# A graph layer with linear attention on one NeuronCore: reordering the weight splits and the last pass, and moving every second high part from VectorE to ScalarE

## The chip, the cores and the metric

The kernel runs on one core of a Trainium2 chip. The core has a matrix engine (TensorE, PE in the rows; its weight loads are listed as PEld), three engines for elementwise work (VectorE or DVE, ScalarE or ACT, GpSimd or POOL) and a queue that issues transfers (SyncE, SP). Each engine takes its instructions in the order in which they are written, and the engines meet through semaphores only. The metric is the device time of one execution in microseconds. All times below are in microseconds unless marked ns.

## The reference

The layer has 1250 nodes of 1024 features and 20000 edges. It normalises the features, adds a graph convolution and a linear attention of the normalised features, and then adds a feed-forward block with quantised weights. The change concerns the attention alone:

```python
def _phi(x, rf, m):                                  # random features, m = 256
    norms_sq = jnp.sum(x * x, axis=-1, keepdims=True)
    proj = jnp.einsum('bhtd,md->bhtm', x, rf)
    scale = jnp.exp(-norms_sq * 0.5) / math.sqrt(m)
    return jnp.concatenate([jnp.cos(proj), jnp.sin(proj)], axis=-1) * scale
Q, K, V = (heads(wq), heads(wk), heads(wv))          # 16 heads of 64
Qf, Kf = _phi(Q, rf, m), _phi(K, rf, m)
KV = jnp.einsum('bhnd,bhnv->bhdv', Kf, V)
QKV = jnp.einsum('bhnd,bhdv->bhnv', Qf, KV)
Z = jnp.maximum(jnp.einsum('bhnd,bhd->bhn', Qf, jnp.sum(Kf, axis=2))[..., None], 1e-06)
out = (QKV / Z).transpose(0, 2, 1, 3).reshape(B, T, D)
return out @ wo.T
...
xn = _layernorm(x, axis=-1)
x = x + gnn(xn) + mix(xn)
x = x + ffn(_layernorm(x, axis=-1))
```

## The kernel before

Four functions follow one another: `node_stage` (normalisation and graph convolution), `attention_stage`, `output_stage` (projection with `wo`) and `feed_forward_stage`. In the attention stage every operand of an exact product is held as two parts, a high part rounded to the type fp32r and a low part that is the rest; a product is then three products (high by high, low by high, high by low). ScalarE usually makes a high part with a copy, and VectorE the low part with a subtraction. For the key features VectorE makes both: the cast at L1060 and the subtraction at L1062.

The stage runs in eight passes (`JP`), one for each pair of heads. The first seven are one hardware loop with the table `Q_PLAN`; the last stands apart, with the table `LAST_Q`. A pass has two phases.

The feature phase goes over `NT` = 10 tiles. For one tile TensorE makes the angles (`k_angles`, L1199), ScalarE rounds them (`rounded`, L883), VectorE takes the remainder (L1017) and its absolute value (L1020), ScalarE makes sine and cosine (L894, L895) into `kf`, and out of `kf` come the high part `kh` and the low part `kl`. Six products with the value matrix (L1222) add the tile to KV. There are two buffers of `kf`, `kh` and `kl`, so tiles 0, 2, 4, 6, 8 use the first ("even") and tiles 1, 3, 5, 7, 9 the second ("odd"). Between the tiles the table `K_PLAN` puts pieces of the pass's query projection (L1165) on TensorE, and ScalarE and VectorE read the finished columns (L848, L850, L965).

The second phase has seven steps. In steps 0 to 5 TensorE makes the query angles (L1241), and the same chain of ScalarE and VectorE makes the query features `qf`. What else stands in a step is the tables' to say: `out` is a product of features with KV (L1265) that reads the query features of the step; `d` is a piece of the division, where part 1 multiplies and takes the maximum (L1039, L1041), part 2 is the reciprocal (L1044) and part 3 multiplies twice (L1047, L1049); `p` is a piece of the key (1) or value (2) projection of the next pass, `v` scales, splits and stores its values, `n` makes norms; `w` splits a weight matrix (0 query, 1 key, 2 value) for a coming pass, with the high part on ScalarE (L824) and the low part on VectorE (L943); `k` makes the first two tiles' angles of the next pass; and `wo`, in the last pass, splits one eighth of the output weight (L834 on ScalarE, L953 on VectorE). At the end of the stage SyncE stores the last result from `ot`.

SyncE's loop loads the raw weights into `w_raw` as their buffers come free (after the low part of the split before). `AHEAD` gives by how many passes the loads and splits of a matrix run ahead, and TensorE waits for the low part by the same number. `raw_ready` (L682) holds ScalarE's split until the raw weights are there and TensorE has done the last product with the old parts. Before pass 0 the list `START` makes that pass's key and value projections, and then a second split of the key and value weights is made for pass 1.

## Time and profile before

| | |
|---|---|
| timed runs, median of 3 | 1574.14 (1573.93 to 1574.14) |
| profiled execution | 1573.5 |
| its span, first to last instruction | 1571.0 |
| mean granted TensorE clock | 0.934 of full |
| TensorE busy | 1376.9 (88%) |
| VectorE busy | 1064.2 (68%) |
| ScalarE busy | 711.7 (45%) |
| GpSimd busy | 149.0 (9%) |

The chances and terms of the prediction are made against the profiled execution; its time of 1573.5 is the span and 2.5 around it. In the rows below, `a_` stands ahead of every buffer of the attention stage: `a_psa` are the two banks that add up KV and take the output products, `a_psg` the three banks for projections, `a_psf` the three for angles.

### The profile page before, as it was taken

To read this page: it belongs to the slowest core of one execution; us is meant where nothing else is said; L and a number is where in the kernel's file an instruction comes from. 1 tells how busy PE (TensorE), PEld (TensorE's weight loads), DVE (VectorE), ACT (ScalarE), POOL (GpSimd) and SP (SyncE) were. 2 spreads that over 40 slices of the span, in tenths; PEclk is the share of its full clock that TensorE was granted. 3 is DMA by queue.
4 is the path that set the end of the run, shared out by engine and by line. 5 is a ranking of instruction groups with operands and counts; after the bars stand their busy time and mean duration, and the time that the engine had idled before them with its cause. 6 is when DMAs were issued, how large, how long until landed. Compare 5 with 4: busy or idle time off the path is not lost. (4 is left out here: it accounts for less than half of the span.)

```text
span 1571.0 us, 27163 instructions
## 1 busy us (share of the span) xinstructions
PE 1376.9 (88%) x8964; PEld 987.6 (63%) x8965; DVE 1064.2 (68%) x1842; ACT 711.7 (45%) x1104; POOL 149.0 (9%) x257
## 2 busy tenths in 40 slices
PE   1898988979999999999999999998759995789995
PEld 1676776766656666666666666675248874566672
DVE  5787777758667495684957849568765666665554
ACT  3333233245556456554555555545610006644553
POOL 4444443410000000000000000000010000000000
PEclk9999999989999999999999999999769997999997
DMA  4212113340010010000100001002153446222221
GB/s 142 88 67 101 61 63 137 111 152 28 1 43 14 13 43 0 27 30 5 51 0 27 30 9 48 0 27 71 42 177 122 159 158 233 92 83 60 70 85 53
DMA packets 50919, 106.84 MB, mean 68 GB/s; under 512 B 16615, under 2 KB 31207, under 8 KB 50502
## 3 DMA queue, kind: packets, MB, share of 16 engines
q1 hardware_dynamic: 50886, 106.43, 19.9%
q8 instruction: 17, 0.28, 0.1%
q14 instruction: 16, 0.13, 0.0%
HBM read 74.17 MB, written 32.25 MB: 68 GB/s over the span
## 5 line engine op out<-in xcount | busy, mean ns | idle before, releaser
L1165 PE MATMUL a_psg<-a_x,a_wt 128*128 128x500 f32 (+1 forms) x1728 | 385.4, 373 | 4.4 <-DVE a_x L993 3.3
L1165 PEld LDWEIGHTS a_psg<-a_x,a_wt 128*128 128x128 f32 x1728 | 299.5, 198 | 89.6 <-issue 35.9
L409 DVE TENSOR_SCALAR n_ohs<-n_iotas,n_edget 125x1256 bf16<-125x1256 int16 x236 | 130.8, 554 | 43.9 <-issue 28.8
L1017 DVE SCALAR_TENSOR_TENSOR a_r<-a_u,a_psf 125x512 f32<-125x512 f32 (+2 forms) x176 | 110.4, 627 | 62.5 <-ACT a_u L883 59.9
L883 ACT ACTIVATE a_u<-a_psf,a_cround 125x512 f32<-125x512 f32 (+2 forms) x176 | 107.1, 641 | 99.3 <-PE a_psf L1199 63.2
L894 ACT ACTIVATE a_qf<-a_r 125x512 f32<-125x512 f32 (+2 forms) x176 | 102.4, 582 | 59.5 <-DVE a_u L1020 59.3
L496 PE MATMUL n_psa<-n_ohd,n_ohs 125*128 125x75 bf16 x2320 | 104.8, 204 | 24.5 <-DVE n_ohd L412 18.4
L1516 PE MATMUL o_pso<-a_x,o_oh 128*125 128x512 f32 x480 | 119.5, 410 | 5.4 <-DVE o_oh L1434 5.4
L895 ACT ACTIVATE a_qf<-a_u,a_cquarter 125x512 f32<-125x512 f32 (+2 forms) x176 | 117.4, 667 | 0.0
L316 ACT ACTIVATE n_sums<-n_psa 125x375 f32<-125x375 f32 x100 | 43.0, 482 | 161.4 <-PE n_psa L502 148.2
L496 PEld LDWEIGHTS n_psa<-n_ohd,n_ohs 125*128 125x128 bf16 x2320 | 91.2, 101 | 33.1 <-DVE n_ohd L412 31.8
L1265 PE MATMUL a_psa<-a_qf,a_kv 128*64 128x500 f32 x480 | 109.1, 597 | 2.8 <-ACT a_qf L895 2.8
L1516 PEld LDWEIGHTS o_pso<-a_x,o_oh 128*125 128x125 f32 x480 | 92.3, 194 | 28.7 <-issue 5.5
L1062 DVE TENSOR_TENSOR a_kl<-a_qf,a_kh 125x1024 fp32r<-125x1024 f32 x80 | 98.0, 1225 | 2.8
L1962 PE MATMUL f_psa<-a_x 125*125 125x512 f32 x360 | 91.0, 403 | 6.0 <-DVE f_z L1870 6.0
L1222 PE MATMUL a_psa<-a_kh,a_vh 125*65 125x512 f32 x160 | 68.6, 429 | 28.4 <-DVE a_kl L1062 28.4
L412 DVE SCALAR_TENSOR_TENSOR n_ohd<-n_nodes,n_edget,n_wpart 125x75 bf16<-125x75 f32 x236 | 84.7, 359 | 7.8 <-POOL n_nodes L263 7.8
L943 DVE TENSOR_TENSOR a_wt<-a_wraw,a_wt 128x1024 fp32r<-128x1024 f32 x26 | 31.6, 1220 | 77.4 <-ACT a_wt L824 77.4
L1962 PEld LDWEIGHTS f_psa<-a_x 125*125 125x125 f32 x360 | 67.6, 189 | 23.1 <-issue 6.1
L1393 POOL MEMSET o_zero<- 1x125 bf16 x1 | 0.2, 194 | 821.1 <-POOLq L541 821.1
L477 PE MATMUL n_psy<-a_x 128*125 128x512 f32 x240 | 65.4, 419 | 10.8 <-DVE a_x L431 10.8
L1020 DVE TENSOR_SCALAR a_u<-a_r 125x512 int32<-125x512 int32 (+2 forms) x176 | 70.5, 400 | 6.1
(281 smaller groups left out, 2179.4 us busy)
## 6 DMA issues: line engine op xcount, KB each, us to landing
a_x<-at_scr SPq DMA_DIRECT2D x12, 625.0 KB, 8.8
at_scr<-n_at SPq DMA_DIRECT2D x50, 125.0 KB, 2.0
n_xin<-in_x_dram SPq DMA_DIRECT2D x12, 512.0 KB, 4.4
o_x<-in_x_dram SPq DMA_DIRECT2D x12, 512.0 KB, 3.9
a_x<-x_scr SPq DMA_DIRECT2D x12, 512.0 KB, 4.1
o_of<-o_scr SPq DMA_DIRECT2D x12, 500.0 KB, 5.8
y_scr<-n_y SPq DMA_DIRECT2D x10, 512.0 KB, 2.7
a_wraw<-in_wk_dram SPq DMA_DIRECT2D x10, 512.0 KB, 3.3
```

What stands on the lines that cost most here:

```text
L409: nc.vector.tensor_scalar(oh_s[par][:, h, :], iota_s[:, :], edge_t[:, 0, bass.ds(c, 1)], None, ALU.is_equal)
L412: nc.vector.scalar_tensor_tensor(out=oh_d[par][:, h, :].rearrange("p (m d) -> p m d", m=PARTS), in0=nodes[par][:, :, :], scalar=edge_t[:, ...
L496: ins = nc.tensor.matmul(ps_a[par][j // 5][:, (j % 5) * PARTS * WIN:(j % 5 + 1) * PARTS * WIN], oh_s[par][:, h, j * TR:j * TR + P], oh_d[p ...
L883: nc.scalar.activation(ub[n % 2][0:rows, 0:size], fea[unit(j, n) % 3][0:rows, 0:size], ACT.Identity, bias=c_round[0:rows, 0:1]).then_inc(s ...
L894: nc.scalar.activation(sin_out, rb[n % 2][0:rows, 0:size], ACT.Sin, scale=-TWO_PI)
L895: nc.scalar.activation(cos_out, ub[n % 2][0:rows, 0:size], ACT.Sin, bias=c_quarter[0:rows, 0:1], scale=-TWO_PI).then_inc(s_sc, 1)
L1017: nc.vector.scalar_tensor_tensor(out=r, in0=u, scalar=ROUND, in1=fea[unit(j, n) % 3][0:rows, 0:size], op0=ALU.subtract, op1=ALU.subtract). ...
L1062: nc.vector.tensor_tensor(kl[k][:, :, :], kf[k], kh[k][:, :, :].bitcast(F32), ALU.subtract).then_inc(s_kl, 1)
L1165: ins = nc.tensor.matmul(bank[:, 0:size], wt[:, m, pw, k, :], xa[:, px, k, o:o + size], start=(n == 0), stop=(n == MM - 1))
L1265: ins = nc.tensor.matmul(product_banks(j, c)[part][rows, :], kv[:, h, f, DH * part:DH * part + DH], qf[:, h, f, 0:size], start=(f == 0 and ...
L1516: ins = nc.tensor.matmul(ps_o[2 * s + b], oh[s][:, po, k, :], wt[:, pw, k, b * 512:(b + 1) * 512], start=(a == 0 and k == 0), stop=(a == 2 ...
L1962: ins = nc.tensor.matmul(ps_a[m][:, :], pa[s][:, j, :], py[:, j, m * 512:(m + 1) * 512], start=(a == 0 and j == 0), stop=(a == 2 and j == ...
```

## The change

Four things change.

The splits in the loop: the value split moves from the end of step 6 to the front of step 1 of the next pass (so it now splits for the pass that it stands in, and `AHEAD` for it is 1 and not 2), the query split from step 5 to the end of step 2; the key split stays at the end of step 3. `raw_ready` gives the value split a wait of its own, TensorE's wait for the low part keeps its number under the name `NEED`, and SyncE's loop loads in the order value, query, key.

The start: the second value split ahead of pass 0 and its load are gone, since step 1 of pass 0 makes it.

The high part of the odd tiles: ScalarE makes it with a copy right after the tile's sine and cosine, in front of the rounding of the next tile. It waits for its own cosine and for the feature product that last read the buffer, and signals with a semaphore of its own. VectorE waits for that in place of its cast.

The last pass: each of the eight `wo` splits and each part of the divisions has another place in `LAST_Q`; in steps 1 to 5 one split stands at the end, and the reciprocals of the first two column blocks move one step later.

```diff
--- before.py
+++ after.py
@@ -610,7 +610,8 @@
         s_sc = sem("a_sincos")
         s_vh = sem("a_v_high")
         s_vl = sem("a_v_low")
-        s_kh = sem("a_k_features_high")
+        s_kh = sem("a_k_features_high_even")
+        s_kho = sem("a_k_features_high_odd")
         s_kl = sem("a_k_features_low")
         s_kv = sem("a_kv_tile")
         s_kvc = sem("a_kv_copied")
@@ -645,20 +646,20 @@
 
         T_ALL = [("t", n) for n in range(3)]
         Q_PLAN = [[("p", 1, 0, 0, 12)],
-                  [("p", 1, 0, 12, MM), ("out", 0, 0), ("p", 1, 1, 0, 12)],
-                  [("p", 1, 1, 12, MM), ("out", 0, 1), ("d", 0, 1), ("d", 0, 2), ("p", 1, 2, 0, MM)],
+                  [("w", 2), ("p", 1, 0, 12, MM), ("out", 0, 0), ("p", 1, 1, 0, 12)],
+                  [("p", 1, 1, 12, MM), ("out", 0, 1), ("d", 0, 1), ("d", 0, 2), ("p", 1, 2, 0, MM), ("w", 0)],
                   [("d", 0, 3), ("n", 1), ("p", 2, 0, 0, 12), ("out", 1, 0), ("p", 2, 0, 12, MM), ("w", 1)],
                   [("p", 2, 1, 0, 12), ("v", 0), ("out", 1, 1), ("d", 1, 1), ("d", 1, 2), ("p", 2, 1, 12, MM)],
-                  [("d", 1, 3), ("p", 2, 2, 0, MM), ("v", 1), ("w", 0), ("out", 2, 0)],
-                  [("v", 2), ("out", 2, 1), ("d", 2, 1), ("k",), ("d", 2, 2), ("d", 2, 3), ("w", 2)]]
+                  [("d", 1, 3), ("p", 2, 2, 0, MM), ("v", 1), ("out", 2, 0)],
+                  [("v", 2), ("out", 2, 1), ("d", 2, 1), ("k",), ("d", 2, 2), ("d", 2, 3)]]
 
         LAST_Q = [[],
                   [("out", 0, 0), ("wo", 0)],
-                  [("out", 0, 1), ("d", 0, 1), ("d", 0, 2)],
-                  [("out", 1, 0), ("d", 0, 3), ("wo", 1), ("wo", 2)],
-                  [("out", 1, 1), ("d", 1, 1), ("d", 1, 2)],
-                  [("out", 2, 0), ("d", 1, 3), ("wo", 3), ("wo", 4)],
-                  [("out", 2, 1), ("d", 2, 1), ("d", 2, 2), ("d", 2, 3), ("wo", 5), ("wo", 6), ("wo", 7)]]
+                  [("out", 0, 1), ("d", 0, 1), ("wo", 1)],
+                  [("d", 0, 2), ("out", 1, 0), ("wo", 2)],
+                  [("d", 0, 3), ("out", 1, 1), ("d", 1, 1), ("wo", 3)],
+                  [("d", 1, 2), ("out", 2, 0), ("wo", 4)],
+                  [("d", 1, 3), ("wo", 5), ("out", 2, 1), ("d", 2, 1), ("d", 2, 2), ("d", 2, 3), ("wo", 6), ("wo", 7)]]
         START = [("p", 1, 0, 0, MM), ("p", 1, 1, 0, MM), ("p", 1, 2, 0, MM), ("n", 1),
                  ("p", 2, 0, 0, MM), ("p", 2, 1, 0, MM), ("v", 0), ("p", 2, 2, 0, MM), ("v", 1), ("v", 2)]
 
@@ -677,12 +678,16 @@
             return found
 
 
-        AHEAD = (1, 2, 2)
+
+        AHEAD = (1, 2, 1)
+        NEED = (1, 2, 2)
 
         def raw_ready(eng, j, m, again=False):
 
             eng.wait_ge(s_raw[m], (32 if again else 16) if j is None else j * 16 + (AHEAD[m] + 1) * 16)
-            if j is not None:
+            if j is not None and m == 2:
+                eng.wait_ge(s_gen, j * NG + NS)
+            elif j is not None:
                 eng.wait_ge(s_gen, j * NG + NS + use(j, ("p", m, 2, 0, MM)) + 1)
             elif again:
                 eng.wait_ge(s_gen, use(None, ("p", m, 2, 0, MM)) + 1)
@@ -763,15 +768,14 @@
             for m in (1, 2, 0):
                 sp.wait_ge(s_wlo[m], 1)
                 sp.dma_start(w_raw[:, m, :], (wq, wk, wv)[m][1]).then_inc(s_raw[m], 16)
-            for m in (1, 2):
-                sp.wait_ge(s_wlo[m], 2)
-                sp.dma_start(w_raw[:, m, :], (wq, wk, wv)[m][2]).then_inc(s_raw[m], 16)
+            sp.wait_ge(s_wlo[1], 2)
+            sp.dma_start(w_raw[:, 1, :], wk[2]).then_inc(s_raw[1], 16)
             def store(j):
                 sp.wait_ge(s_ot, j * 3 + 6)
                 sp.dma_start(o_scr[bass.ds(j, 1), :, :].rearrange("a p n -> p (a n)"), ot[:, :]).then_inc(s_st, 16)
 
             with sp.Fori(0, LAST) as j:
-                for m in (1, 0, 2):
+                for m in (2, 0, 1):
                     nxt = sp.snap((j + AHEAD[m] + 1) % JP)
                     sp.wait_ge(s_wlo[m], j + AHEAD[m] + 1)
                     sp.dma_start(w_raw[:, m, :].rearrange("p (a n) -> p a n", a=1),
@@ -874,8 +878,7 @@
             w_high(None, 0)
             for piece in START:
                 read(None, piece)
-            for m in (1, 2):
-                w_high(None, m, again=True)
+            w_high(None, 1, again=True)
 
             def rounded(j, n, rows, size):
                     act.wait_ge(s_sc, j * NU + n + 1)
@@ -905,6 +908,11 @@
                         else:
                             act.wait_ge(s_out, j * 6 + 6)
                         sincos(t - 1, TR, 512, kf[k][:, 1, :], kf[k][:, 0, :])
+                        if k == 1:
+                            act.wait_ge(s_sc, j * NU + t + 2)
+                            if t - 1 >= 2:
+                                act.wait_ge(s_kv, j * NT + t - 2)
+                            nc.scalar.activation(kh[k][:, :, :], kf[k], ACT.Copy).then_inc(s_kho, 1)
                     for piece in K_PLAN[t - 1] if t > 0 else ():
                         read(j, piece)
 
@@ -1006,8 +1014,7 @@
             w_low(None, 0)
             for piece in START:
                 read(None, piece)
-            for m in (1, 2):
-                w_low(None, m, again=True)
+            w_low(None, 1, again=True)
 
             def remainder(j, n, rows, size):
 
@@ -1057,8 +1064,11 @@
                         dve.wait_ge(s_sc, j * NU + t + 2)
                         if t - 1 >= 2:
                             dve.wait_ge(s_kv, j * NT + t - 2)
-                        nc.vector.tensor_copy(kh[k][:, :, :], kf[k]).then_inc(s_kh, 1)
-                        dve.wait_ge(s_kh, j * NT + t)
+                        if k == 0:
+                            nc.vector.tensor_copy(kh[k][:, :, :], kf[k]).then_inc(s_kh, 1)
+                            dve.wait_ge(s_kh, j * (NT // 2) + t // 2 + 1)
+                        else:
+                            dve.wait_ge(s_kho, j * (NT // 2) + t // 2)
                         nc.vector.tensor_tensor(kl[k][:, :, :], kf[k],
                                                 kh[k][:, :, :].bitcast(F32), ALU.subtract).then_inc(s_kl, 1)
                     for piece in K_PLAN[t - 1] if t > 0 else ():
@@ -1156,7 +1166,7 @@
                     m, c, first, end = piece[1:]
                     o, size = chunk(c)
                     if c == 0 and first == 0:
-                        pe.wait_ge(s_wlo[m], 1 if j is None else j + AHEAD[m])
+                        pe.wait_ge(s_wlo[m], 1 if j is None else j + NEED[m])
                     if j is None and m == 1:
                         pe.wait_ge(s_xl, CH[c][0] + CH[c][1])
                     for n in range(first, end):
```

How this moves the instructions is shown for three places. The first is VectorE at the end of a pass of the loop, from the last division of the pass to the first two tiles of the next: `a_wt` is the split weight, `a_kh` and `a_kl` the parts of the key features. Before:

```order
L1044 RECIPROCAL a_psg<-a_psg 128x250
L1046 REGISTER_ALU
L1047 TENSOR_TENSOR a_ot<-a_psg,a_ot 128x250
L1048 REGISTER_ALU
L1049 TENSOR_TENSOR a_ot<-a_psg,a_ot 128x250
L943 TENSOR_TENSOR a_wt<-a_wraw,a_wt 128x1024
L1091 REGISTER_ALU
L1091 COMPARE_AND_BRANCH
L1060 CAST a_kh<-a_qf 125x1024
L1062 TENSOR_TENSOR a_kl<-a_qf,a_kh 125x1024
L1017 SCALAR_TENSOR_TENSOR a_r<-a_u,a_psf 125x512
```

After, the same place:

```order
L1051 RECIPROCAL a_psg<-a_psg 128x250
L1053 REGISTER_ALU
L1054 TENSOR_TENSOR a_ot<-a_psg,a_ot 128x250
L1055 REGISTER_ALU
L1056 TENSOR_TENSOR a_ot<-a_psg,a_ot 128x250
L1101 REGISTER_ALU
L1101 COMPARE_AND_BRANCH
L1068 CAST a_kh<-a_qf 125x1024
L1072 TENSOR_TENSOR a_kl<-a_qf,a_kh 125x1024
L1024 SCALAR_TENSOR_TENSOR a_r<-a_u,a_psf 125x512
```

The value split has left the place between the last division and the first cast. The second place is ScalarE at the start of the feature phase, tiles 0 to 2. Before:

```order
L894 ACTIVATE a_qf<-a_r 125x512
L895 ACTIVATE a_qf<-a_u,a_cquarter 125x512
L881 REGISTER_ALU
L882 REGISTER_ALU
L883 ACTIVATE a_u<-a_psf,a_cround 125x512
L904 ISA
L894 ACTIVATE a_qf<-a_r 125x512
L895 ACTIVATE a_qf<-a_u,a_cquarter 125x512
```

After, the same place:

```order
L897 ACTIVATE a_qf<-a_r 125x512
L898 ACTIVATE a_qf<-a_u,a_cquarter 125x512
L912 REGISTER_ALU
L915 ACTIVATE a_kh<-a_qf 125x1024
L885 REGISTER_ALU
L886 ACTIVATE a_u<-a_psf,a_cround 125x512
L907 ISA
L897 ACTIVATE a_qf<-a_r 125x512
L898 ACTIVATE a_qf<-a_u,a_cquarter 125x512
```

The copy of the odd tile stands between its cosine and the next tile's rounding. The third place is VectorE in the last pass, from the first half of the second column block's division on (`a_x` holds the split output weight there). Before:

```order
L1039 TENSOR_TENSOR a_psg<-a_psg,a_ot 128x500
L1041 TENSOR_SCALAR a_psg<-a_psg 128x500
L1044 RECIPROCAL a_psg<-a_psg 128x500
L1017 SCALAR_TENSOR_TENSOR a_r<-a_u,a_psf 128x250
L1020 TENSOR_SCALAR a_u<-a_r 128x250
```

After, the same place:

```order
L1046 TENSOR_TENSOR a_psg<-a_psg,a_ot 128x500
L1048 TENSOR_SCALAR a_psg<-a_psg 128x500
L961 TENSOR_TENSOR a_x<-a_wraw,a_x 128x1024
L1024 SCALAR_TENSOR_TENSOR a_r<-a_u,a_psf 128x250
L1027 TENSOR_SCALAR a_u<-a_r 128x250
L1024 SCALAR_TENSOR_TENSOR a_r<-a_u,a_psf 128x250
L1027 TENSOR_SCALAR a_u<-a_r 128x250
L1051 RECIPROCAL a_psg<-a_psg 128x500
```

A split has come ahead of the next step's remainders, and the reciprocal behind them.

## Rows read from the trace of the kernel before

**Rows 1.** Waits, whole span: engine, what waited, releaser: total, times, longest.

```profile
ACT a_u L883 <- PE a_psf L1199: 63.2, 23, 3.7
...
PE a_psa L1222 <- DVE a_kl L1062: 28.4, 15, 3.8
```

**Rows 2.** Timeline around a pass start: start, length, engine, line, operation; brackets: idle before.

```profile
461.36 2.09 PE L1165 MATMUL a_psg<-a_x,a_wt 128*128 128x500 f32 x8
461.46 1.27 ACT L883 ACTIVATE a_u<-a_psf,a_cround 125x512 f32<-125x512 f32 x2 [3.71 <-PE a_psf L1199]
...
464.28 2.08 PE L1165 MATMUL a_psg<-a_x,a_wt 128*128 128x500 f32 x8
...
466.92 1.22 DVE L943 TENSOR_TENSOR a_wt<-a_wraw,a_wt 128x1024 fp32r<-128x1024 f32 x1
...
468.05 0.69 DVE L1060 CAST a_kh<-a_qf 125x1024 fp32r<-125x1024 f32 x1
...
468.77 1.23 DVE L1062 TENSOR_TENSOR a_kl<-a_qf,a_kh 125x1024 fp32r<-125x1024 f32 x1
...
470.05 0.69 PE L1222 MATMUL a_psa<-a_kh,a_vh 125*65 125x512 f32 x1 [3.68 <-DVE a_kl L1062]
...
479.56 0.40 PE L1222 MATMUL a_psa<-a_kh,a_vh 125*65 125x512 f32 x1
...
480.95 1.29 PE L1165 MATMUL a_psg<-a_x,a_wt 128*128 128x500 f32 x5
```

**Rows 3.** Windows: by engine busy time (instructions), then granted clock, DMA share, GB/s.

```profile
470.05:476.98 6.93, 6.93 (x26) 4.62 (x27) 5.65 (x8) 2.03 (x4) 0.00 (x0) 0.57 0.36 140
569.48:576.21 6.73, 6.73 (x26) 4.60 (x26) 5.64 (x8) 2.04 (x4) 0.00 (x0) 0.59 0.37 133
...
sum 46.22, PE 46.22 PEld 31.34 DVE 39.42 ACT 14.28 POOL 0.00; mean PE 6.60 PEld 4.48 DVE 5.63 ACT 2.04 POOL 0.00
...
1122.14:1128.49 6.35, 6.35 (x17) 1.71 (x18) 3.59 (x6) 4.05 (x8) 0.00 (x0) 0.55 0.42 145
```

**Rows 4.** Groups by line: ScalarE's weight copies; busy, mean ns, idle before.

```profile
L824 ACT ACTIVATE a_wt<-a_wraw 128x1024 fp32r<-128x1024 f32 x26 | 27.3, 1053 | 2.9 <-PEq L63 2.9
```

**Rows 5.** Timeline, steps 1 and 2 of a pass in the loop.

```profile
532.41 0.70 ACT L895 ACTIVATE a_qf<-a_u,a_cquarter 128x500 f32<-128x500 f32 x1
...
535.02 3.57 PE L1265 MATMUL a_psa<-a_qf,a_kv 128*64 128x500 f32 x16
```

**Rows 6.** Timeline, first output product of the last pass.

```profile
1104.42 5.05 PE L1265 MATMUL a_psa<-a_qf,a_kv 128*64 128x500 f32 x16 [2.81 <-ACT a_qf L895]
```

**Rows 7.** Timeline, later steps and end of the last pass.

```profile
1114.82 1.25 ACT L883 ACTIVATE a_u<-a_psf,a_cround 128x500 f32<-128x500 f32 x2
...
1115.34 3.29 DVE L1044 RECIPROCAL a_psa<-a_psa 128x500 f32<-128x500 f32 x1
...
1122.14 6.42 PE L1265 MATMUL a_psg<-a_qf,a_kv 128*64 128x500 f32 x16 [2.18 <-ACT a_qf L895]
...
1130.05 3.29 DVE L1044 RECIPROCAL a_psg<-a_psg 128x500 f32<-128x500 f32 x1
...
1142.74 3.49 DVE L953 TENSOR_TENSOR a_x<-a_wraw,a_x 128x1024 fp32r<-128x1024 f32 x3
```

**Rows 8.** Timeline, tiles 7 and 8 of the first pass in the rows above.

```profile
490.38 0.72 ACT L895 ACTIVATE a_qf<-a_u,a_cquarter 125x512 f32<-125x512 f32 x1
...
491.73 0.59 ACT L848 ACTIVATE a_qt<-a_psg 128x500 fp32r<-128x500 f32 x1 [0.63 <-PE a_psg L1165]
...
491.86 1.22 DVE L1062 TENSOR_TENSOR a_kl<-a_qf,a_kh 125x1024 fp32r<-125x1024 f32 x1
...
496.64 0.44 PE L1222 MATMUL a_psa<-a_kh,a_vh 125*65 125x512 f32 x1 [0.29 <-DVE a_kl L1062]
```

**Rows 9.** Timeline, the start ahead of pass 0.

```profile
365.94 2.35 DVE L943 TENSOR_TENSOR a_wt<-a_wraw,a_wt 128x1024 fp32r<-128x1024 f32 x2
...
368.95 0.98 PE L1199 MATMUL a_psf<-a_bd,a_kt 64*125 64x256 f32 x12 [1.76 <-DVE a_r L1017]
```

## The prediction, made before the change was run

> **What bounds the kernel now.** I read the waits first. TensorE is the busiest engine of the attention stage, and of all that it waits for the longest total is the first product with the key features, held by VectorE's low part `a_kl`: 28.4 us in 15 waits [rows 1]. Fifteen is one wait at the start of seven of the eight passes and one short one near the end of the features of each of the eight. The timeline around one pass start shows the long kind [rows 2]. TensorE's last weight products start at 464.28 and run 2.08, so it is free at 466.36. It then sits idle 3.68 until 470.05, because VectorE is still at the low part of the first feature tile (468.77, 1.23 long, so it ends at 470.00). Ahead of that on VectorE stands a weight split, 466.92 to 468.14, and the cast of 0.69 [rows 2]. So at this place VectorE's order, not its total work, ends the wait.
>
> The idle costs a second time. The windows from the first feature product of a pass to the next show a granted clock of 0.57 and 0.59 of full in the first two, and 6.60 us on the mean over the seven [rows 3]. At the full clock the same work is six feature products in 1.39 (479.56 to 480.95), and eight weight products with the angle products behind them in 2.92 (461.36 to 464.28, the next group) [rows 2]: 4.31. So 2.3 us per pass are lost at the lower of the two levels (1.2 instead of 2.4 GHz), after an idle of 3.7.
>
> The last pass is another stage: no projections fill TensorE there, and VectorE's reciprocals of 3.29 stand in the chain.
>
> **Weight splits out of the pass's end.** Per pass, two VectorE subtractions (1.22 each [rows 2]) and two ScalarE copies (1053 ns [rows 4]) leave the last two steps. The split of the value weights stands directly before the cast. Without it the cast starts where the split started, one issue interval earlier: 468.05 - 466.92 gives 1.13, so the idle falls from 3.68 to 2.55. The cosines it reads are ready by then: ScalarE loses a copy of its own ahead of them. The split of the query weights stands earlier and I give it nothing: the roundings of the next pass start at 461.46, held by TensorE's angle products [rows 2], and VectorE waits for them with or without it. Seven passes at 1.13 make 7.9 us.
>
> Where the splits go they must be hidden. The value split comes after step 1's cosines, where ScalarE and VectorE both wait for TensorE next. The query split is the tighter one: it comes ahead of step 3's roundings and remainders and delays them by at most a subtraction and its wait, 1.3. The cosine that they lead to ended at 532.41 + 0.70 = 533.11, and the product that reads it started at 535.02 behind other products [rows 5]: 1.9 of slack, 0.6 left. If that were gone, 0.7 us per pass would come back. The weight loads on SP's queue now wait in the order value, query, key, which is the order of the splits, a pass ahead of use: nothing is queued behind a late wait, and the store of a pass is freed 1.1 sooner.
>
> **What the shorter idle does to the clock.** No row has an idle of 2.55. In the last pass an idle of 2.81 was followed by sixteen output products in 5.05 where they take 3.57 [rows 5], a loss of 1.5; one of 2.18 by the same in 6.42, a loss of 2.85 at a mean clock of 0.55 [rows 3, 6, 7]. So gaps of this size still bring the clock down. Bounds: 0 and 2.85. I take 1.6, near the 2.81 row, which is nearest in length. That gives back 2.3 - 1.6 = 0.7 per pass, 4.9 in all.
>
> The Trainium skill ("TensorE: Matmul & The Clock Gate", section "Why this matters for your kernels") asks that idle gaps between bursts of matmuls be kept short, because an idle array falls back to half clock. By that rule a shorter idle may keep the clock up altogether; the 2.18 row speaks against it here. It is the first rival below.
>
> **The odd tiles' high part on ScalarE.** 40 casts of 0.69 leave VectorE [rows 2], and 40 copies come to ScalarE; the nearest row is ScalarE's copy of 1024 columns, 1053 ns [rows 4]. Each stands between the cosine of its own tile and the rounding of the next, with two waits: for its own cosine, and for the feature product that last read the buffer. Behind it in ScalarE's queue are the next rounding (so TensorE's later angles) and, at tiles 1 and 7 of this count, the read of the query projection. ScalarE has room: it waits for angle products 23 times for 63.2 us, 2.75 each [rows 1]. In the middle of the phase TensorE's products set the pace, and neither the lost cast nor the copy moves the end.
>
> The end of the phase is different, since TensorE waits 0.29 for tile 8 there [rows 8]. Tile 7's cosine ends at 490.38 + 0.72 = 491.10; with a step for its own signal the copy runs from 491.2 to 492.25, and the subtraction, which started at 491.86, starts at 492.35. The read of the projection (491.73) moves as far, and the chain over tile 8 keeps that 0.5. So the stall grows from 0.29 to 0.8: +0.5 in eight passes, 4.0 us lost. Bounds: 0 (VectorE, a cast lighter at tile 5, takes it up) and 1.05, the whole copy.
>
> The Trainium skill ("VectorE: DVE Perf Modes", section "The perf-mode tier table (the rule you actually need)") puts a copy of 4-byte data in SBUF at twice the speed of a two-tensor operation on VectorE. The rows agree (0.69 for the cast against 1.22 and 1.23 for the subtractions [rows 2]), and by that rule the change moves the cheapest VectorE step to an engine on which it takes longer.
>
> **The start.** Before pass 0 one of two value/key splits goes (the pair starts at 365.94 and takes 2.35 [rows 9]), and TensorE's idle of 1.76 until VectorE's remainder shrinks by 1.1.
>
> **The last pass.** Two reciprocals of 3.29 (1115.34 and 1130.05) each stood before the next step's remainder [rows 7]. Walking the new order: the reciprocal at 1115.34 gives way to a split whose ScalarE copy goes ahead of the roundings of 1114.82. So the copy ends 1115.85, the subtraction 1117.1, and the next remainder starts 1.5 sooner than after the reciprocal (1118.6). The product at 1122.14 then starts at 1120.6 and, if still at the slow clock, ends 1127.1. VectorE meanwhile does the reciprocal, a split (to 1123.7), the next remainders (1.4) and a division end (1.35), to 1126.5, then first half and split after 1127.1, to 1129.8. There the following remainder starts, 3.5 before the end of the second reciprocal's old place (1133.3). That reciprocal and two more splits (3.29 + 2 x 1.22 + 1.4) now lie between it and the final division, which so ends only 1.1 to 1.9 sooner; I take 1.6. Behind it two subtractions remain instead of three (3.49 [rows 7]); the output store then ends last, and I take 0.4 of the 1.2. Together 2.0, bounds 0.5 and 3.5.
>
> **Sum.** -7.9 - 4.9 + 4.0 - 1.1 - 2.0 = -11.9. The profiled execution took 1573.5 (span 1571.0 and 2.5 around it), the median of the timed runs is 1574.1, 0.6 higher. From 1573.5 that is 1561.6, and on the timed scale 1562.
>
> **Rivals.** First, the clock stays up at the pass starts: then the full 2.3 is saved in seven passes (16.1 instead of 4.9), and TensorE reaches tile 8 earlier, so the stall there takes its upper bound (8.4 instead of 4.0): 6.8 better, 1555. For it: an idle of 1.76 in the start left the twelve angle products behind it at 0.98, with no sign of a lower clock in them [rows 9]. Against: the rows of 2.18 and 2.81.
>
> Second, the feature phase is paced by ScalarE and VectorE, and what TensorE gains at its start it waits off at tile 8. Then only the start and the last pass remain, 3.1: 1571. For it: the wait of 0.29 exists already in every pass. Against: in mid-phase the roundings wait for TensorE's angles, so that chain starts earlier when TensorE does.
>
> Third, slower: ScalarE becomes the pacemaker of the features. Place: the copy's wait for the feature product, with the next rounding behind it. It decides once copy and wait exceed the 2.75 that ScalarE has per two tiles; held 2.1 beyond its 1.05, the excess of 0.4 comes 40 times, +16: 1578. For it: ScalarE is in order and now waits for TensorE twice per pair. Against: in the rows the product in question is done before the cosine ends.
>
> **Chances.** Forecast 0.65, with 1557 to 1567 as its own range (the tile 8 term between 0 and 1.05 moves it 4 either way); clock stays up 0.14; waited off 0.13; ScalarE paces 0.04; 0.04 for larger effects of the last pass. The range 1553 to 1571 takes in the first rival and reaches to the second. A measurement here can tell about 0.2%, 3.1 us, from no change. Faster by more: 0.65 + 0.14, half of the second rival and half of the last case, 0.87; within: 0.08; slower: the third rival and a quarter of the last case, 0.05.
>
> **What would show it.** Right: the idle before the first feature product near 2.5 in seven passes; first to second product 5.5 to 6.3; the idle at tile 8 0.5 to 1; the copy on ScalarE near 1.05; the pass period down by 1.3 (99.4 from 470.05 to 569.48 [rows 3]); the attention stage ending about 12 sooner. Wrong: an idle still above 3.4 (another link of the chain is late), mid-phase waits for `a_kl` at odd tiles (ScalarE paces), or a granted clock of 1.00 behind the pass starts.

## The result: twice the forecast gain, and it came from the clock

The changed kernel takes 1549.04 (1546.24 to 1560.10, 4 runs) where the one before takes 1574.14. The ratio is 0.9852 with an interval of 0.9804 to 0.9900; a second series gave 0.9846 (0.9816 to 0.9875). That is 25 less. The forecast was 12 less, 1562 in a range of 1553 to 1571, so the time lies outside the range on the fast side. The profiled execution took 1546.24, its span 1544.3. The run of 1560.10 has no trace; its mean granted clock of 0.946, against 0.955 to 0.960 in the other three, points at clock lost in that run.

The windows over the seven looped passes, from the first feature product of pass 0 to that of the last pass, hold the main lesson. Columns as in [rows 3]. Before:

```profile
373.12:1064.76 691.64, 663.63 (x3585) 445.10 (x3584) 486.91 (x736) 383.31 (x651) 0.00 (x0) 0.95 0.06 21
1064.76:1146.23 81.47, 61.70 (x298) 33.66 (x298) 64.35 (x90) 46.57 (x77) 0.00 (x0) 0.81 0.20 71
```

After, the same stretches:

```profile
372.16:1040.93 668.77, 639.10 (x3585) 428.20 (x3585) 465.24 (x701) 417.69 (x687) 0.00 (x0) 1.00 0.07 23
1040.93:1117.63 76.70, 55.59 (x298) 31.22 (x298) 60.46 (x85) 50.12 (x81) 0.00 (x0) 0.91 0.20 66
```

The seven passes are 22.9 shorter (691.64 to 668.77). TensorE runs the same 3585 products in 24.5 less busy time (663.63 to 639.10) at a granted clock of 1.00 instead of 0.95. Its idle time, the difference of the first two columns, did not fall: 28.0 before, 29.7 after. So all that was gained in the passes is clock. The last pass is 4.8 shorter up to VectorE's last split (81.47 to 76.70), but only 3.6 of that arrive: the next stage's first instruction comes 81.76 after the last pass's first feature product before (1146.52), and 78.19 after (1119.12). The stretch from the stage's first instruction to the first feature product gave 1.6, and all that lies outside the stage took 1.4 more; together that is the 26.7 between the two spans.

Where the idle time went is shown by TensorE's waits over the seven passes, after ([rows 1] has the first one before):

```profile
PE a_psa L1232 <- DVE a_kl L1072: 25.4, 15, 2.9
PE a_psa L1275 <- ACT a_qf L898: 5.1, 7, 0.7
```

The second line is a wait that the kernel before did not have. The timeline of a pass start answers [rows 2]:

```profile
462.86 2.08 PE L1175 MATMUL a_psg<-a_x,a_wt 128*128 128x500 f32 x8
...
465.16 0.42 DVE L1056 TENSOR_TENSOR a_ot<-a_psg,a_ot 128x250 f32<-128x250 f32 x1
...
465.78 0.69 DVE L1068 CAST a_kh<-a_qf 125x1024 fp32r<-125x1024 f32 x1 [0.20 <-ACT a_qf L898]
...
467.79 0.44 PE L1232 MATMUL a_psa<-a_kh,a_vh 125*65 125x512 f32 x1 [2.85 <-DVE a_kl L1072]
```

The idle ahead of the first feature product is 2.85 here and 2.8 in the later passes, down from 3.68. The windows from the first to the second feature product answer [rows 3] (two of seven, and their sum):

```profile
467.79:472.05 4.26, 4.26 (x26) 3.00 (x26) 4.16 (x7) 2.04 (x4) 0.00 (x0) 1.00 0.10 38
563.36:567.63 4.27, 4.27 (x27) 3.01 (x27) 4.17 (x7) 2.04 (x4) 0.00 (x0) 1.00 0.10 39
...
sum 29.79, PE 29.78 PEld 21.01 DVE 29.06 ACT 14.27 POOL 0.00; mean PE 4.25 PEld 3.00 DVE 4.15 ACT 2.04 POOL 0.00
```

4.25 on the mean instead of 6.60, at full clock in all seven. Below, a start is said to fall when this window has a granted clock under 1.00. There is a second place. In the middle of a pass TensorE does twenty narrow products for the norms and then twelve wide ones. Before, the wide ones were slow in six of seven passes (a fall at the norms); one of them, with a granted clock of 1.00 in the narrow products and of 0.62 from there to the output product (530.56 to 535.02):

```profile
528.38 2.31 PE L1147 MATMUL a_psf<-a_hsel,a_sq 128*125 128x2 f32 x20
530.56 4.53 PE L1165 MATMUL a_psg<-a_x,a_wt 128*128 128x500 f32 x12
```

After, in none:

```profile
523.62 1.06 ACT L828 ACTIVATE a_wt<-a_wraw 128x1024 fp32r<-128x1024 f32 x1
...
523.89 2.31 PE L1157 MATMUL a_psf<-a_hsel,a_sq 128*125 128x2 f32 x20
526.06 3.00 PE L1175 MATMUL a_psg<-a_x,a_wt 128*128 128x500 f32 x12
...
529.05 0.69 ACT L898 ACTIVATE a_qf<-a_u,a_cquarter 128x500 f32<-128x500 f32 x1
...
529.78 1.48 PE L1275 MATMUL a_psa<-a_qf,a_kv 128*64 128x500 f32 x6 [0.72 <-ACT a_qf L898]
```

### The profile page after: what moved, and what is told of

Same layout as the page of the kernel before. It is cut to its first block and busy times, and to the rows that moved or that the text cites. A ratio compares the mean times of both kernels' runs of the same rounds, so it can differ in the third digit from the quotient of the medians.

```text
span 1544.3 us, 27206 instructions
## 1 busy us (share of the span) xinstructions
PE 1346.2 (87%) x8964; PEld 968.0 (63%) x8965; DVE 1036.7 (67%) x1801; ACT 748.3 (48%) x1143; POOL 146.9 (10%) x257
## 5 line engine op out<-in xcount | busy, mean ns | idle before, releaser
L1175 PE MATMUL a_psg<-a_x,a_wt 128*128 128x500 f32 (+1 forms) x1728 | 366.1, 359 | 4.3 <-DVE a_x L1001 3.3
L1175 PEld LDWEIGHTS a_psg<-a_x,a_wt 128*128 128x128 f32 x1728 | 284.0, 189 | 84.4 <-issue 34.5
L1232 PE MATMUL a_psa<-a_kh,a_vh 125*65 125x512 f32 x160 | 65.2, 408 | 26.2 <-DVE a_kl L1072 26.2
L1275 PEld LDWEIGHTS a_psa<-a_qf,a_kv 128*64 128x64 f32 x480 | 32.9, 139 | 69.0 <-issue 60.1
```

Of the source, the lines that this page charges most:

```text
L1175: ins = nc.tensor.matmul(bank[:, 0:size], wt[:, m, pw, k, :], xa[:, px, k, o:o + size], start=(n == 0), stop=(n == MM - 1))
L1275: ins = nc.tensor.matmul(product_banks(j, c)[part][rows, :], kv[:, h, f, DH * part:DH * part + DH], qf[:, h, f, 0:size], start=(f == 0 and ...
```

## The experiments

Theory 1 was that the length of the idle at the pass start decides the clock. Theory 2 was that the moment at which the idle comes decides as well, so that a change can move the falls without shortening anything. The expectations of the runs name them by these numbers. Three runs put one part of the change each into the kernel before.

**The splits alone.** In the kernel before: the two split tables, the start and the load order of the change.

> The kernel before with the weight splits moved as in the change (loop, start, load order) and nothing else. Theory 1 (the length of the idle ahead of the first feature product decides the clock): that idle falls from 3.68 to about 2.8, the clock stays at full behind it, and a pass takes 95 to 95.6, so about 23 less over seven passes and the last pass unchanged: 1550 to 1553. Theory 2 (the clock falls by where the idles lie in time, and the change happened to put them well): the idle is also 2.8, but some passes keep a stretch at half clock: 1553 to 1570, other pass lengths than 95.6.

Measured: 1557.22 (1553.79 to 1562.12), ratio 0.9900 (0.9867 to 0.9933). The idle is 2.81, as in the changed kernel, but three of the seven starts still fell. One clean and one fallen window:

```profile
471.20:475.45 4.25, 4.25 (x26) 3.01 (x26) 4.15 (x7) 2.03 (x4) 0.00 (x0) 1.00 0.10 38
567.71:573.53 5.82, 5.82 (x27) 4.10 (x27) 5.65 (x8) 2.05 (x4) 0.00 (x0) 0.71 0.07 28
```

The same idle with both outcomes in one execution: theory 1 alone does not hold. Two thirds of the gain are here (1.0% of 1.5%).

**The odd tiles' high part alone.**

```diff
+                        if k == 1:
+                            act.wait_ge(s_sc, j * NU + t + 2)
...
+                            nc.scalar.activation(kh[k][:, :, :], kf[k], ACT.Copy).then_inc(s_kho, 1)
```

> The kernel before with the odd tiles' high part on ScalarE and nothing else. Theory 1: the idle at the pass start stays at 3.68, the clock still falls behind it, and the wait at tile 8 grows by 0.43 per pass: 3 to 4 slower than before, 1577. Theory 2: a pass of another length can miss the falls with the idle unchanged: anywhere from 1553 to 1577.

Measured: 1571.62 (1567.30 to 1575.92, 10 runs), ratio 0.9984 (0.9968 to 1.0001), which can't be told from no change. All seven starts fell at the idle of 3.69 and the wait at tile 8 grew by 0.43, as theory 1 wants; but the falls were shorter in this trace (6.06 on the mean instead of 6.60), only three passes fell at the norms instead of six, and that paid for it.

**The last pass alone.** The new `LAST_Q` in the kernel before.

> The kernel before with the new order of the last pass and nothing else. Both theories: seven passes as before, the last pass 4 to 5 shorter (it was 4.8 shorter in the changed kernel): 1569 to 1570. If the last pass gains only behind the other changes, 1574.

Measured: 1572.44 (1568.98 to 1576.44, 10 runs), ratio 0.9983 (0.9969 to 0.9997), 2.7 less and not the 4 to 5 expected; in the trace the next stage starts 79.01 after the first feature product instead of 81.76. The product of the three ratios is 0.9867, within the interval of the change's own 0.9852, so the sum of the parts comes out. The runs without one part, below, show that the parts are not independent all the same.

**The changed kernel once more.**

> The changed kernel itself, once more. Theory 1 (the length of the idle alone decides the clock): the idles are the same as before, about 2.81 at each pass start, so the clock again stays at full in all eight passes, and the executions agree: 1546 to 1550. Theory 2, as the run of the splits alone left it (an idle of 2.81 is near the edge, and whether the clock falls depends on when it comes): the same idles, but other executions hold stretches at half clock, and the times spread as they did, 1546 to 1560.

Measured: 1550.43 (1545.90 to 1551.33). The trace repeats the first to 0.1: seven passes of 668.79, no fall in them. The spread that theory 2 expected did not show in this series, but the run of 1560.10 in the first belongs to the same kernel. The span is 4.8 longer all the same, because the first pass starts later (at 376.75 instead of 372.16): over all traces that moment lies between 371.62 and 379.16, so a few microseconds between two single executions can come from ahead of the passes.

**A longer idle, by half a cast and by a whole one.** In the changed kernel the first tile's cast is done half once more, or wholly once more (shown; the half takes `0:1`):

```diff
+                        if t == 1:
+                            nc.vector.tensor_copy(kh[k][:, 0:2, :], kf[k][:, 0:2, :]).then_inc(s_kh, 1)
+                            dve.wait_ge(s_kh, j * (NT // 2 + 1) + 1)
...
```

> The changed kernel with half of the first tile's cast done twice in each pass, so that the idle ahead of the first feature product is about 0.45 longer (3.25). Theory 1: either all seven pass starts fall (2.3 + 0.45 each: 1568) or none does (1552). Theory 2: some of the seven fall, 1553 to 1566, and the mean clock lies between that of the changed kernel (0.956) and of the one before (0.934).

> The changed kernel with the whole first cast done twice in each pass: the idle is about 0.8 longer, 3.6, as long as in the kernel before. Theory 1 and 2: the clock falls at every pass start, as it did in each of the 21 starts with an idle of 3.69 seen so far, 2.3 + 0.8 per pass and more where the fall reaches the norms: 21 to 27 longer, 1570 to 1576, the whole gain gone. A third theory, that the query or tile products elsewhere changed the clock and not this idle: 5.6 longer, 1555.

Measured: 1563.21 (1555.78 to 1568.25) with an idle of 3.27, and 1568.98 (1565.46 to 1572.99) with 3.54. The windows of the second run, first and last of seven, none of them at full clock:

```profile
470.61:476.23 5.62, 5.62 (x27) 3.77 (x27) 4.95 (x7) 2.04 (x4) 0.00 (x0) 0.73 0.00 0
...
1063.75:1069.53 5.78, 5.78 (x26) 3.96 (x26) 4.86 (x7) 2.04 (x4) 0.00 (x0) 0.70 0.85 272
```

Six of seven starts fell with 3.27, seven of seven with 3.54. Seven times 0.73 of idle, 5.1, cost 19: the idle at the pass start is the place, and the third theory is out.

**A shorter idle by one table entry.** `("d", 2, 2)` goes ahead of `("k",)` in the last step of `Q_PLAN` of the changed kernel.

> The changed kernel with one entry of the table moved: the reciprocal of the third column block ahead of the next pass's first two tiles, not behind. By the durations of the trace the remainders start 0.9 later and the first cast 0.9 to 1.0 earlier against TensorE, so the idle ahead of the first feature product falls from 2.81 to about 1.9. Theory 1: 6 less than the changed kernel, 1543. Theory 2: 6 less and the spread of the times gone, since 1.9 is away from the edge: 1541 to 1544. If TensorE's own angles are delayed by the later remainders, nothing: 1549.

Measured: 1547.33 (1545.29 to 1547.48), ratio 0.9835 (0.9810 to 0.9860). The idle is 1.43 and no start falls, but TensorE waits 0.41 for the later remainders, and five of seven passes now fall at the norms. Of 10.0 less idle in the seven passes (29.67 to 19.67) their length kept 2.5. Theory 2 had not foreseen that the falls would come elsewhere.

**The changed kernel without one part.** Once with all casts back on VectorE, once with the old `LAST_Q`.

> The changed kernel with all high parts of the key features made by VectorE again, the other three edits kept. If the parts add (alone the move was worth 2.6 less): 1552. If the move pays only through the clock of this layout: the wait at tile 8 falls back to 0.29 and nothing else changes, so 3 less than the changed kernel where the clock stays up, 1546. If the splits without it are left with falls at some pass starts, as in their run alone: 1554 to 1556.

> The changed kernel with the old order of the last pass. The last pass took 4.8 less in the trace of the changed kernel, so it should come back: 1554. If it adds as it did alone (2.6): 1552. The seven passes stay at 95.5 each and the clock stays up in them.

Measured: 1558.41 (1553.97 to 1568.27), ratio 0.9914 (0.9880 to 0.9948), without the copies on ScalarE; and 1550.44 (1548.57 to 1552.46), ratio 0.9839 (0.9823 to 0.9855), with the old last pass. The first has four fallen starts and two fallen norms, and its passes that stay at full clock take 95.7 instead of 95.6: the copy on ScalarE does next to nothing by its own work, and the seven passes are slower by falls (674.30 instead of 668.77). So the copies, worth 2.5 alone, are worth some 9 here. The second cannot be told from the changed kernel by its time, where 2.6 to 5 more were expected; in its trace the next stage starts 79.92 after the first feature product of the last pass instead of 78.19.

**The query split back in step 5.**

```diff
-                  [("p", 1, 1, 12, MM), ("out", 0, 1), ("d", 0, 1), ("d", 0, 2), ("p", 1, 2, 0, MM), ("w", 0)],
+                  [("p", 1, 1, 12, MM), ("out", 0, 1), ("d", 0, 1), ("d", 0, 2), ("p", 1, 2, 0, MM)],
...
-                  [("d", 1, 3), ("p", 2, 2, 0, MM), ("v", 1), ("out", 2, 0)],
+                  [("d", 1, 3), ("p", 2, 2, 0, MM), ("v", 1), ("w", 0), ("out", 2, 0)],
```

SyncE's loads follow the new order of the splits (value, key, query).

> The changed kernel with the query split back in step 5, the value split where the change put it. The prediction gave the query split in step 2 a slack of 0.6 that the trace of the changed kernel shows overdrawn: TensorE waits 0.73 per pass for a query feature. If that split is the cause, the wait is gone and a pass takes 94.8: 5 less, 1544 to 1545, with the idle at the pass start unchanged at 2.8. If the wait stays, another step is late, 1550. If the shorter passes bring falls of the clock with them: up to 1552.

Measured: 1559.37 (1556.74 to 1567.44), ratio 0.9911 (0.9878 to 0.9944), 10 slower than the changed kernel, which none of the expectations held. The wait for the query feature is gone, so that split was its cause. But every start falls now, with the idle unchanged; the seven passes, and one start:

```profile
375.00:1052.98 677.98, 653.40 (x3585) 437.28 (x3585) 465.07 (x701) 418.51 (x687) 0.00 (x0) 0.97 0.06 23
```

```profile
860.53 0.45 PE L1232 MATMUL a_psa<-a_kh,a_vh 125*65 125x512 f32 x1 [2.80 <-DVE a_kl L1072]
```

Idle fell by 5.1 (29.67 to 24.58), busy time rose by 14.3 for the same products. The one pass without a fall, the first, took 94.75 instead of 95.6.

**The same with work in place of the wait.** The query split is in step 5 again, and in step 3 TensorE does the first product of the value projection three times more; the result is overwritten.

> The kernel with the query split back in step 5, and in step 3 of each looped pass TensorE does the first product of the value projection three times more (its result is overwritten), 0.78 of work, so that the pass is as long as in the changed kernel without any new wait. If the moment of the idle decides: the falls at the pass starts go, passes of 95.5 to 95.6, 1549 to 1551, so 9 faster with more work. If the idles or the other engines' work decide: the falls stay and the work adds its length, 1559 + 5 = 1564.

Measured: 1552.85 (1551.60 to 1555.23), ratio 0.9872 (0.9846 to 0.9898): 6.5 less than without the added work, though TensorE does 4.8 more (15 products in 3.68 where 12 took 3.00, seven times), and the two kernels' runs do not overlap. In the traces the seven passes are 2.7 shorter (677.98 to 675.32), so some 7.5 less is lost to falls; another 3.4 lies ahead of the first pass, where the kernels are the same, and so is not the work's doing. Five of seven starts stay at full clock; the seven passes, and a clean and a fallen start of this execution:

```profile
371.62:1046.94 675.32, 650.73 (x3605) 437.16 (x3606) 464.80 (x701) 418.50 (x687) 0.00 (x0) 0.99 0.06 23
...
753.44:757.72 4.28, 4.28 (x27) 3.01 (x27) 4.18 (x7) 2.05 (x4) 0.00 (x0) 1.00 0.10 39
848.88:855.84 6.96, 6.96 (x26) 4.63 (x26) 4.96 (x7) 2.04 (x4) 0.00 (x0) 0.57 0.06 24
```

The idles are 2.8 in both kernels, and what ends them is the same cast and subtraction. The products were added some 37 ahead of the next pass's first feature product (620.82 and 657.99 in one pass). So at this length of idle neither its length nor what ends it decides. In this execution four starts stay clean and the fifth falls, though the five passes ahead of them are the same program and alike to 0.02 (95.44 to 95.46), with no fall in them. All that the records show to differ is the moment at which the idle comes; what makes a moment good stays open.

**The same work in the changed kernel.**

> The changed kernel with the same three products more in each looped pass; all its waits are kept. If the moment of the idle decides: passes of 96.3 put the idle elsewhere from pass to pass, so some pass starts fall, 1556 to 1565. If the idle alone decides: no falls, 0.78 per pass, 5.5 in all, 1555.

Measured: 1548.30 (1546.24 to 1552.39), ratio 0.9837 (0.9810 to 0.9863), as without it. The expectation missed: the products filled the wait of 0.73 for the query feature, so clean passes stayed at 95.6; one of seven starts fell, and the norms of another pass (twelve wide products in 4.44). It shows that this wait was free room, but it doesn't test the moment.

**A much shorter idle.** The query split in step 5, and the first tile's cast and low part of the next pass directly behind the remainders of its first two tiles, with the third division's reciprocal in halves around them:

```diff
-                  [("v", 2), ("out", 2, 1), ("d", 2, 1), ("k",), ("d", 2, 2), ("d", 2, 3)]]
+                  [("v", 2), ("out", 2, 1), ("d", 2, 1), ("d", 2, 2), ("k",), ("d", 0, 0), ("d", 2, 5), ("d", 2, 3)]]
...
+            def first_tile(j):
+                dve.wait_ge(s_sc, j * NU + 3)
+                nc.vector.tensor_copy(kh[0][:, :, :], kf[0]).then_inc(s_kh, 1)
...
```

> The kernel of the run before, and the first tile's cast and low part of the next pass made directly behind the remainders of its first two tiles, ahead of the end of the third division, whose reciprocal is done in two halves around them. By the trace's durations the idle ahead of the first feature product falls from 2.8 to about 0.6. With the clock up throughout: 2.2 less per pass on top of 0.7, 20 in all, 1529 to 1531. If falls come at the norms of most passes as in the run with the division first: 1533 to 1538. If the remainder of the third tile is now late and TensorE waits for the second: 1540.

Measured: 1541.48 (1537.88 to 1544.43), ratio 0.9786 (0.9765 to 0.9808). The idle is 0.73 and no start falls; five of seven passes fall at the norms, as the second expectation had it (its 1533 to 1538 was too low), and each such pass takes 95.0 to 95.2 instead of 93.1 to 93.5. Busy time of the seven passes, and the norms of one of them:

```profile
373.75:1035.77 662.02, 648.10 (x3585) 432.83 (x3585) 463.39 (x705) 417.17 (x686) 0.00 (x0) 0.99 0.07 23
```

```profile
523.38 2.31 PE L1171 MATMUL a_psf<-a_hsel,a_sq 128*125 128x2 f32 x20
525.56 4.52 PE L1189 MATMUL a_psg<-a_x,a_wt 128*128 128x500 f32 x12
```

**The norms in two halves.** The last version, with ten of the twenty narrow products ahead of the twelve wide ones (`n0`) and ten behind (`n`):

```diff
-                  [("d", 0, 3), ("n", 1), ("p", 2, 0, 0, 12), ("out", 1, 0), ("p", 2, 0, 12, MM), ("w", 1)],
+                  [("d", 0, 3), ("n0", 1), ("p", 2, 0, 0, 12), ("n", 1), ("out", 1, 0), ("p", 2, 0, 12, MM), ("w", 1)],
```

> The version with the shortest idle at the pass start, and the twenty narrow norm products of step 3 done in two halves with twelve wide products between them. If the run of narrow products brings the falls that are left (5 of 7 passes, 2.0 each): they go, passes of 93.1, 1530 to 1532. If half of them in a row is still enough: 1541, as without. If the ScalarE exponential that reads the norms is late now: 1542 to 1545.

Measured: 1531.09 (1528.87 to 1532.37), ratio 0.9734 (0.9710 to 0.9759), 43 less than the kernel before and 18 less than the changed one. No fall is left in the seven passes:

```profile
371.83:1025.16 653.33, 639.29 (x3584) 428.86 (x3585) 463.45 (x705) 417.19 (x686) 0.00 (x0) 1.00 0.06 23
```

```profile
521.31 1.22 PE L1172 MATMUL a_psf<-a_hsel,a_sq 128*125 128x2 f32 x10
522.40 2.97 PE L1191 MATMUL a_psg<-a_x,a_wt 128*128 128x500 f32 x12
525.20 1.15 PE L1172 MATMUL a_psf<-a_hsel,a_sq 128*125 128x2 f32 x10
```

The idle of the seven passes is as in the version before (14.0 and 13.9); all 8.8 are busy time. With twenty narrow products in a row five of seven passes fell, with ten none. In the changed kernel twenty in a row brought no fall in 21 passes (both its traces and the old last pass), so the moment counts here as well; and as the new order also shortens the pass, to 93.4, the runs do not show that the halves alone did it.

Over all traces the starts with the clock below full, of the seven in each trace, stand so against the idle ahead of them:

| idle at the pass start | traces | starts that fell |
|---|---|---|
| 0.7 to 1.5 | division first, both early versions | 0 of 21 |
| 2.6 to 2.9 | changed kernel twice, old last pass | 0 of 21 |
| 2.6 to 2.9 | splits alone, no copies, query split back, both with added work | 17 of 35 |
| 3.1 to 3.6 | half a cast more, a cast more | 13 of 14 |
| 3.7 to 3.8 | before, copies alone, last pass alone | 21 of 21 |

## Why the prediction was wrong, step by step

**What bounds the kernel:** right. The first feature product at the pass start was the place, and a longer idle there took the gain away again.

**The splits out of the pass's end:** mis-sized by a fifth. The idle fell by 0.83 to 0.88 at six starts, not by 1.13, and by 6.4 at the seven together instead of 7.9: the cast does not start right behind the last multiplication but 0.20 later (465.58 to 465.78). The loop's branch back now lies in that gap. At the seventh start, behind the loop's last round, there is no gap (the multiplication ends at 1038.92, the cast starts at 1038.84) and the idle fell by the forecast 1.13 (3.78 to 2.65). That points at the branch; it was not tried.

**The query split in step 2:** missed. "0.6 left" was a wait of 0.72 to 0.73 in every pass. The delay itself was held by its bound of 1.3: from the start of the norms to the end of the cosine it is 4.73 before (528.38 to 533.11) and 5.85 after (523.89 to 529.74), 1.12 more. The slack was wrong. The 1.9 of [rows 5] was read behind wide products that ran 4.53 at the low clock; at 3.00 it is 0.4. The row of 530.56, shown above, is TensorE's row right ahead of the product that was read.

**What the shorter idle does to the clock:** the step that failed. It took a loss of 1.6 at each start from the output products of the last pass [rows 6, 7], where the measured loss is 0, and so gave back 0.7 where 2.35 came back. Those rows had idles of 2.81 and 2.18 with falls, and the pass starts had 2.8 without: an idle of this length does not settle the clock. Nor were the rows alike. Right ahead of both, TensorE had waited already, with only 1.35 and 0.61 of products in between:

```profile
1100.26 1.35 PE L1241 MATMUL a_psf<-a_qt,a_bd 64*128 64x500 f32 x6 [1.70 <-DVE a_r L1017]
...
1119.35 0.61 PE L1241 MATMUL a_psf<-a_qt,a_bd 64*128 64x250 f32 x6 [0.85 <-DVE a_r L1017]
```

Ahead of the changed kernel's pass starts TensorE had not waited for 30. That this is why the two rows fell was not tried. The granted clock of 1.00 behind the starts is one of the prediction's own signs of being wrong. The Trainium skill ("TensorE: Matmul & The Clock Gate", section "Why this matters for your kernels") wants the idle between bursts kept short. The traces agree at both ends (0 of 21 starts at 1.5 and less, 34 of 35 from 3.1 on); in between the length alone does not decide (17 of 56). The norms had no term at all: the twelve wide products lost 1.3 to 2.4 in six passes, 9.5 together. That the idle of 2.8 left every start of the changed kernel's traces at full clock is in part luck: with the query split elsewhere the same idle fell in all seven, and the change would have been worth 14.

**The odd tiles' high part:** right in place and size. The copy takes 1059 ns (1053 was taken), and the wait at tile 8 is 0.71 to 0.77, 0.8 forecast. That leaving the part out brings falls, some 9 in the time, was not foreseen.

**The start:** TensorE's idle went from 1.76 to 0.62, the 1.1 of the forecast. **The last pass:** 3.6 instead of 2.0, up to the next stage. With the old order in the changed kernel it was 1.8 shorter (81.76 to 79.92), by the clock at its start (6.57 to 4.24 from first to second product before and after); the order gave the other 1.7, and 2.7 alone. The division's 1.6 was so about right, and the 0.4 for the shorter row of splits was nothing: in all four traces the next stage starts 3.7 to 3.8 behind the issue of the output store (1142.86 before, 1115.39 after), which says that the store, and not the splits, ended the stage in both kernels.

**The rivals:** the first, that the clock stays up, is what happened, with 0.14. Its price fell short as well (1555): it had the 16 of the starts, but not the 9 of the norms, and charged 8.4 at tile 8 where 3.0 came in seven passes. The second and third did not come: over the seven passes TensorE waits for `a_kl` at the starts and at tile 8 alone, 15 times in all.

## What to carry to other kernels

Add up TensorE's busy time and its idle time apart, over the same products, before costing a wait: here the waits changed places, 1.7 more in all, and all the gain of the passes was clock. A slack read behind products that ran at the low clock shrinks when the clock comes back. A wait of a length that only sometimes brings the clock down (2.6 to 3.3 here) is worth shortening well past that, and a run of narrow products is worth watching, because an edit elsewhere in the pass can bring the falls back: moving one split took 0.7 of waiting out of each pass and cost 10.

## What the runs showed of the hardware

Added TensorE work can make a kernel faster: 4.8 more of it left the seven passes 2.7 shorter in the traces (and the runs 6.5), since two starts fell and not seven. What sets the favourable moment stays open: the runs show that it is neither the idle's length alone nor which engine ends it, and that with an idle of 2.8 all 21 starts of three traces with passes of 95.4 to 95.6 kept the clock up, while all seven fell behind a first pass that was 0.8 shorter. The clock can also fall without an idle: behind twenty narrow products in a row (128x2 each, 2.31 in all, themselves at a granted clock of 1.00) the twelve wide ones ran at 0.62 and took 4.53 instead of 3.00, in up to six of seven passes and in none of others. With 2.97 of wide products between two runs of ten there was no fall in seven passes.
